# First pair of sequences taken one sequence at a time, with its normalization on VectorE and another set of identity products on TensorE

### What is the reference?

```python
def fenwick_mask(T):
    m = np.zeros((T, T), dtype=bool)
    for i in range(T):
        ...
        step = 1
        while i - step >= 0:
            m[i, i - step] = True
            step *= 2
    m &= np.tril(np.ones((T, T), dtype=bool))
    return jnp.asarray(m)

def attn(x, W_qkv, b_qkv, W_proj, b_proj):
    B, T, C = x.shape                     # 16, 512, 128
    qkv = (x @ W_qkv + b_qkv).reshape(B, T, 3, H, Dh)     # H 16, Dh 8
    q, k, v = jnp.transpose(qkv, (2, 0, 3, 1, 4))
    attn = jnp.einsum('bhtd,bhsd->bhts', q, k) * Dh ** -0.5
    attn = jax.nn.softmax(jnp.where(mask, attn, -jnp.inf), axis=-1)
    out = jnp.einsum('bhts,bhsd->bhtd', attn, v)
    return jnp.transpose(out, (0, 2, 1, 3)).reshape(B, T, C) @ W_proj + b_proj

def ffn(x, W_r, W_k, W_v, mu_r, mu_k):
    x_prev = x shifted by one token, zeros first
    xr = mu_r * x + (1.0 - mu_r) * x_prev
    xk = mu_k * x + (1.0 - mu_k) * x_prev
    k_act = jnp.square(jax.nn.relu(xk @ W_k.T))
    return jax.nn.sigmoid(xr @ W_r.T) * (k_act @ W_v.T)

x = x + layernorm(attn(layernorm(x)))
x = x + layernorm(ffn(layernorm(x)))
```

### What does the change do?

Before, the fill is two ordinary slots: the first takes statistics of both sequences of pair 0, gets the coefficients of both at once on GpSimd, and ScalarE normalizes them, after it has waited for all small weights, loaded its table and copied two transposed weights. After, every engine has a `begin()` of its own for the first pair. GpSimd works out the coefficients of each sequence by itself, VectorE normalizes both sequences, the preparation of the projection on VectorE is cut in two (the bias rows go to the slot after), the weights of the feed-forward part are transposed later on TensorE, ScalarE copies them later, and w_proj is loaded ahead of them with semaphores for each set of weights. ScalarE runs one small Tanh as its first activation. An identity product now has 128 columns and not 256. Sixteen stand at the very start instead of 6 wide ones, 30 instead of 11 wide ones stand before the transposes of the first pair's probabilities, and some stand between the steps of the fill. In the first drain slot there are 12 and 8 narrow ones instead of 6 and 3 wide ones.

```diff
...
-            slot((0, 0), None, None)
-            slot((0, 1), (0, 0), None)
+        first = (0, 0)
+
+        def schedule(engine, begin, slot):
+
+            begin()
...
             load_batches((0, 0))
-            sp.dma_start(w_qkv[:, :], W_qkv).then_inc(w_loaded, 16)
+            sp.dma_start(w_qkv[:, :], W_qkv).then_inc(wqkv_loaded, 16)
+            sp.dma_start(w_proj[:, :], W_proj).then_inc(wproj_loaded, 16)
             for n, w in enumerate((W_r, W_k, W_v)):
-                sp.dma_start(w_ffn[:, n, :], w).then_inc(w_loaded, 16)
-            sp.dma_start(w_proj[:, :], W_proj).then_inc(w_loaded, 16)
+                sp.dma_start(w_ffn[:, n, :], w).then_inc(wffn_loaded, 16)
             load_batches((0, 1))
...
+            def first_coef1(s):
+
+                at = slice(s, s + 1)
+                pool.wait_ge(mv_ready["ln1"], s + 1)
+                nc.gpsimd.tensor_tensor(veps["ln1"][:, at, :], mv["ln1"][:, at, :, 1], eps_col[:, at, :], ALU.add).then_inc(first_step, 1)
+                nc.gpsimd.tensor_tensor(negm1[0][:, at, :], mv["ln1"][:, at, :, 0], minus_one[:, at, :], ALU.mult).then_inc(first_step, 1)
+                pool.wait_ge(first_step, 3 * s + 2)
+                nc.gpsimd.tensor_tensor(rstd["ln1"][:, at, :], veps["ln1"][:, at, :], minus_half[:, at, :], ALU.pow).then_inc(first_step, 1)
+                pool.wait_ge(first_step, 3 * s + 3)
+                nc.gpsimd.tensor_tensor(shift["ln1"][:, at, :], negm1[0][:, at, :], rstd["ln1"][:, at, :], ALU.mult).then_inc(first_coef, 1)
+
+            def begin():
+                first_coef1(0)
+                first_coef1(1)
+                nc.gpsimd.tensor_scalar(negm1_c[0][:, :, :], mv["ln1"][:, :, :, 0], -C ** -0.5, EPS_SHARE, ALU.mult, ALU.add)\
+                  .then_inc(first_coef, 1)
+                slot((0, 1), first, None)
...
+
+            def prepare_bias_rows():
+
+                dve.wait_ge(wp_step, 6)
                 nc.vector.tensor_copy(bp_part[:, 0, :], bp_c[:, :]).then_inc(bp_step, 1)
...
+            def first_normalize(s):
+
+                dve.wait_ge(first_coef, s + 1)
+                for j in range(NJ):
+                    last = nc.vector.tensor_scalar(xn[s][:, j, :], x_sb[0][:, s, j, :], rstd["ln1"][:, s, j:j + 1],
+                                                   shift["ln1"][:, s, j:j + 1], ALU.mult, ALU.add)
+                last.then_inc(xn_ready, 1)
+
+            def begin():
+                statistics_x(first, 0)
+                statistics_x(first, 1)
+                first_normalize(0)
+                first_normalize(1)
+                prepare_projection()
+                slot((0, 1), first, None)
...
                 if f:
                     statistics_x(f, 1)
-                    if not b:
-                        prepare_projection()
+                    if not c:
+                        prepare_bias_rows()
...
             act.dma_start(bp_all[:, :], b_proj.rearrange("(a c) -> a c", a=1).broadcast_to([P, C])).then_inc(mixes_loaded, 16)
-            act.wait_ge(wT_ps, 1)
-            act.wait_ge(mixes_loaded, 64)
-            for n, w in ((1, wk_t), (2, wv_t)):
-                nc.scalar.activation(w[:, :], ff_ps[:, n, :], ACT.Copy)
-
-            def prepare_gate_weights():
-
+
+            def prepare_ffn_weights():
+
+                act.wait_ge(wT_ps, 1)
+                for n, w in ((1, wk_t), (2, wv_t)):
+                    nc.scalar.activation(w[:, :], ff_ps[:, n, :], ACT.Copy)
                 act.wait_ge(mu_ready, 1)
                 nc.scalar.activation(wr_cur[:, :], ff_ps[:, 0, :], ACT.Copy, scale=mu_col[:, 0:1])
...
-                if f and not b:
-                    prepare_gate_weights()
...
+            def begin():
+                act.wait_ge(pool_const, 1)
+                nc.scalar.activation(th[0][:, 0, 0:1], ident2[:, 0:1], ACT.Tanh)
+                act.wait_ge(mixes_loaded, 64)
+                transposed_x(first, 0)
+                keys(first, 0)
+                transposed_x(first, 1)
+                keep_x(first)
+                keys(first, 1)
+                values(first, 0)
+                prepare_ffn_weights()
+                slot((0, 1), first, None)
...
             def keep_clock(free, n):
 
                 for _ in range(n):
-                    nc.tensor.matmul(free, ident, ident2[:, :], start=True, stop=True)
-
-            pe.wait_ge(pool_const, 8)
-            keep_clock(at_ps[1][:, 0:2, :], 6)
-            pe.wait_ge(w_loaded, 80)
-            for n in range(3):
-                last = nc.tensor.transpose(ff_ps[:, n, :], w_ffn[:, n, :], ident)
-            last.then_inc(wT_ps, 1)
+                    nc.tensor.matmul(free, ident, ident, start=True, stop=True)
+
+
+            def transpose_ffn_weights():
+                pe.wait_ge(wffn_loaded, 48)
+                for n in range(3):
+                    last = nc.tensor.transpose(ff_ps[:, n, :], w_ffn[:, n, :], ident)
+                last.then_inc(wT_ps, 1)
...
-                    keep_clock(sc_ps[:, 0:2, :], 6)
+                    keep_clock(sc_ps[:, 0, :], 12)
                 if c:
                     transpose_x1(c, 0)
                 if c and not b:
-                    keep_clock(sc_ps[:, 0:2, :], 3)
+                    keep_clock(sc_ps[:, 0, :], 8)
...
                     transpose_x1(c, 1)
                 if b:
-                    if not c:
-                        keep_clock(at_ps[1][:, 0:2, :], 11)
                     transpose_probabilities(b)
...
+            def begin():
+                free = at_ps[1][:, 0, :]
+                pe.wait_ge(pool_const, 1)
+                keep_clock(free, 16)
+                transpose_x(first, 0)
+                keep_clock(free, 2)
+                pe.wait_ge(wqkv_loaded, 16)
+                keys(first, 0)
+                queries(first, 0)
+                pe.wait_ge(k_ready, 1)
+                transpose_x(first, 1)
+                keep_clock(free, 2)
+                keys(first, 1)
+                transpose_ffn_weights()
+                pe.wait_ge(k_ready, 2)
+                values(first, 0)
+                pe.wait_ge(pool_const, 8)
+                scores(first, 0, 0)
+                keep_clock(free, 3)
+                scores(first, 0, 1)
+                queries(first, 1)
+                scores(first, 0, 2)
+                keep_clock(free, 7)
+                scores(first, 1, 0)
+                keep_clock(free, 4)
+                scores(first, 1, 1)
+                scores(first, 1, 2)
+                pe.wait_ge(v_ready, 1)
+                values(first, 1)
+                keep_clock(free, 30)
+                transpose_probabilities(first)
+                keep_clock(free, 5)
+                add_values(first, 0, PV_POOL, 0, start=True)
+                add_values(first, 0, PV_DVE, 0)
+                pe.wait_ge(v_ready, 2)
+                transpose_x((0, 1), 0)
+                add_values(first, 0, PV_POOL, 1)
...
```

More of the change, by code:

```diff
@@ L146, in attention_ffn_block @@
         out_free = [sem(f"out_free{i}") for i in range(2)]
-        w_loaded, mixes_loaded = sem("w_loaded"), sem("mixes_loaded")
+        wqkv_loaded, wproj_loaded, wffn_loaded = sem("wqkv_loaded"), sem("wproj_loaded"), sem("wffn_loaded")
+        mixes_loaded = sem("mixes_loaded")
+        first_step, first_coef = sem("first_step"), sem("first_coef")
         pool_const, wT_ps = sem("pool_const"), sem("wT_ps")
@@ L200, in halves @@
             return q * 4 + (2 * par + h + 1)
-        def schedule(engine, slot):
-            slot((0, 0), None, None)
-            slot((0, 1), (0, 0), None)
+        first = (0, 0)
+        def schedule(engine, begin, slot):
+            begin()
             with engine.Fori(1, PAIRS // 2) as q:
@@ L337, in coef1 @@
                 nc.gpsimd.tensor_scalar(negm1_c[par][:, :, :], mv["ln1"][:, :, :, 0], -C ** -0.5, EPS_SHARE, ALU.mult, ALU.add)
-                scale("ln1", pairs(pair), slice(0, 2), mv["ln1"][:, :, :, 1], eps_col).then_inc(rstd_ready["ln1"], 1)
-                pool.wait_ge(rstd_ready["ln1"], pairs(pair))
+                scale("ln1", pairs(pair) - 1, slice(0, 2), mv["ln1"][:, :, :, 1], eps_col).then_inc(rstd_ready["ln1"], 1)
+                pool.wait_ge(rstd_ready["ln1"], pairs(pair) - 1)
                 nc.gpsimd.tensor_tensor(shift["ln1"][:, :, :], negm1[par][:, :, :], rstd["ln1"][:, :, :], ALU.mult)\
                   .then_inc(coef_ready["ln1"], 1)
+            def first_coef1(s):
[13 more added lines that the diff above has]
+                slot((0, 1), first, None)
             def coef2(pair, s):
@@ L433, in slot @@
                     residual1(b, 1)
-            schedule(pool, slot)
+            schedule(pool, begin, slot)
         @block.vector
@@ L449, in prepare_projection @@
                 nc.vector.memset(bp_rows[:, :, :], 0.0).then_inc(bp_step, 1)
+                dve.wait_ge(wproj_loaded, 16)
                 dve.wait_ge(mixes_loaded, 64)
-                dve.wait_ge(w_loaded, 80)
```

(27 more changed lines are left out.)

### What did one profiled run look like?

The page is one execution under the profiler, slowest core; times in us unless marked ns, Lnnn a source line. Parts: engine busy times, 40 slices in busy tenths (PEclk is TensorE's granted clock), DMA queues, the critical chain, the costliest instruction groups (busy, mean ns, idle before and its releaser), DMA issues.

```text
span 340.6 us, 6346 instructions
## 1 busy us (share of the span) xinstructions
PE 283.9 (83%) x2040; PEld 214.1 (63%) x2055; DVE 266.8 (78%) x685; ACT 245.6 (72%) x693; POOL 246.4 (72%) x343
## 2 busy tenths in 40 slices
PE   5667679979997899899996999789978997897660
PEld 4332568569864787498745884588647873787540
DVE  4488858798988988889889897989889878891141
ACT  0530236897699778977898689977997789658961
POOL 4100496649995999689986999599959996697514
PEclk9779959989999999979999999999999999999995
DMA  6011001200031003100300011100010011000101
GB/s 172 13 63 64 0 0 61 66 2 1 19 106 64 0 0 123 62 0 0 123 30 32 0 62 62 62 0 35 27 62 0 1 63 62 2 1 3 62 0 62
DMA packets 7216, 13.31 MB, mean 39 GB/s; under 512 B 1312, under 2 KB 2080, under 8 KB 7200
## 3 DMA queue, kind: packets, MB, share of 16 engines
q1 hardware_dynamic: 5216, 8.85, 7.4%
q10 hardware_dynamic: 1984, 4.26, 3.4%
HBM read 4.72 MB, written 4.19 MB: 26 GB/s over the span
## 4 chain that ended last, share of the span: by engine, by line
POOL 51%; ACT 16%; PE 13%; DVE 10%; issue 6%; DMA 2%; POOLq 1%; ACTq 0%; DVEq 0%
POOL pv L240 25%; POOL ln_rstd L329 8%; ACT xn L713 5%; ACT xn L624 5%; POOL prob L368 5%; PE at_ps L848 3%; POOL ln_rstd L346 3%; POOL x L385 3%; DVE total L524 2%; ACT yn L627 2%; POOL ln_rstd L354 2%; DMA bp_all<-in_L_attn_b_proj 2%; PE sc_ps L824 2%; PE xk_ps L805 2%; DVE qk L506 2%
## 5 line engine op out<-in xcount | busy, mean ns | idle before, releaser
L506 DVE SCALAR_TENSOR_TENSOR qk<-q_ps,b_col,k_sb 128x512 f32<-128x512 f32 (+2 forms) x192 | 102.2, 608 | 17.7 <-PE q_ps L811 17.7
L240 POOL TENSOR_TENSOR pv<-probT,v_sb 128x512 f32<-128x512 f32 (+2 forms) x118 | 98.6, 870 | 2.3 <-ACT probT L664 2.3
L848 PEld LDWEIGHTS at_ps<-ident,pv 128*128 128x128 f32 x640 | 74.0, 143 | 18.5 <-issue 9.4
L848 PE MATMUL at_ps<-ident,pv 128*128 128x128 f32 x640 | 82.3, 276 | 1.8 <-POOL pv L240 1.8
L368 POOL TENSOR_TENSOR prob<-prob,inv 128x640 f32<-128x640 f32 x16 | 24.7, 1546 | 35.9 <-DVE inv L527 35.3
L231 DVE TENSOR_TENSOR pv<-sc_ps,v_sb 128x512 f32<-128x512 f32 x64 | 40.0, 676 | 4.3 <-PE sc_ps L833 3.9
L824 PE MATMUL sc_ps<-qk,head_sum 128*32 128x512 f32 (+1 forms) x384 | 38.0, 526 | 2.2 <-DVE qk L506 2.2
L624 ACT ACTIVATE un<-u,ln_shift,ln_rstd 128x128 f32<-128x128 f32 x64 | 26.4, 483 | 8.8 <-POOL ln_shift L362 8.8
L346 POOL TENSOR_TENSOR ln_rstd<-ln_var,minus_half 128x4 f32<-128x4 f32 x16 | 16.3, 1019 | 22.5 <-ACT xn L713 22.5
L329 POOL TENSOR_TENSOR ln_rstd<-ln_veps,minus_half 128x4 f32<-128x4 f32 (+1 forms) x24 | 30.0, 1249 | 1.9
L870 PE MATMUL xk_ps<-wr_cur,xe 128*128 128x128 f32 x128 | 27.4, 298 | 4.7 <-ACT v_sb L654 3.9
(11 more groups left out here) (96 smaller groups left out, 582.9 us busy)
## 6 DMA issues: line engine op xcount, KB each, us to landing
x_sb<-in_L_attn_x SPq DMA_DIRECT2D x16, 256.0 KB, 2.9
x_res<-x_sb ACTq DMA_DIRECT2D x8, 512.0 KB, 2.9
out<-o_sb SPq DMA_DIRECT2D x7, 512.0 KB, 2.8
out<-o_sb SPq DMA_DIRECT2D x2, 256.0 KB, 2.0
w_qkv<-in_L_attn_W_qkv SPq DMA_DIRECT2D x1, 192.0 KB, 3.9
w_ffn<-in_L_ffn_W_r SPq DMA_DIRECT2D x1, 64.0 KB, 4.2
bp_all<-in_L_attn_b_proj ACTq DMA_DIRECT2D x1, 64.0 KB, 6.3
w_ffn<-in_L_ffn_W_k SPq DMA_DIRECT2D x1, 64.0 KB, 4.5
```

The costliest lines, as they stand in the source:

```text
L240: last = eng.tensor_tensor(pv[s][:, n, js:js + blocks, :].rearrange("p j (h d) -> p (j h) d", d=DH), probT[s][:, w, jt * H:(jt + blocks) * ...
L506: last = nc.vector.scalar_tensor_tensor(qk[s][:, n, jt, pt], q_ps[:, jt, pt], b_col[:, 0:1], k_sb[s][:, js, ps], ALU.add, ALU.mult)
L848: last = nc.tensor.matmul(at_ps[s][:, jt, :], pv[s][:, m, js, :], ident2[:, P - a:2 * P - a], start=start and m == groups[n][0] and jt == ...
```

### What were the times without the change?

| | |
|---|---|
| time of the profiled execution | 342.36 us |
| its span in the profile | 340.6 us |
| TensorE busy | 283.9 us (83%) |
| VectorE busy | 266.8 us (78%) |
| ScalarE busy | 245.6 us (72%) |
| GpSimd busy | 246.4 us (72%) |
| granted TensorE clock, mean of the span | 0.953 |
| granted clock, 15 to 20 us | 0.62 |
| granted clock, 30 to 40 us | 1.00 |
| granted clock, 45 to 50 us | 0.55 |
| granted clock, 280 to 330 us | 1.00 |
| softmax of the first pair starts (VectorE, mx) | 33.33 us |
| last transfer of a small weight lands (bp_all) | 8.66 us |
| score products of the second pair start (VectorE, qk) | 52.46 us |

### What did the forecast say?

The prediction took a serial chain in the fill, up to the second pair's score products at 52.46 us, as the bound. 338.4 minus 6.1 (earlier second score block) minus 0.3 (clock after softmax) gave 332.0 us, range 329.5 to 334.4.

### What happened to the run time?

New time over old: 0.9851, so faster.

| | before | after |
|---|---|---|
| median, 4 runs each | 339.38 us | 335.25 us |
| lowest to highest | 338.12 to 340.46 us | 334.81 to 335.49 us |
| profiled execution | 342.36 us | 335.49 us |
| its span | 340.6 us | 333.7 us |
| its mean granted clock | 0.953 | 0.983 |

The ratio is 0.9851, with a 95% interval of 0.9812 to 0.989: 1.5% faster. The medians differ by 4.1 us and the two traces by 6.9 us. That these two numbers are not the same is what most of this study is about. In 25 further runs on one chip the kernel before had a median of 340.57 us (338.2 to 343.2).

A forecast was written before the change was run, and what follows sets the result against it.

The forecast's parts named there:

- the first term of the sum: Fill, second score block: starts near 20.1 instead of 26.18 us, 6.1 us earlier, taken from 338.4 us.
- the first score block at 12.4 us: Fill, first pair on VectorE: first block of score products starts at about 12.4 us, 5.3 us earlier.
- the second near 20.1: Fill: second score block starts near 20.1 us, no longer held by keys and queries (0.88 us idle before).
- bound by VectorE's own order: Before the first score block: VectorE's normalizations and shortened projection preparation (some 2 us) end after TensorE's keys and queries.
- the queries, forecast for 11.5 us: Fill, TensorE at the upper clock: transposes, keys and queries ready at about 11.5 us.
- The 0.3 us for the clock after the softmax: Transposes of the first pair's probabilities: 1.3 to 1.5 instead of 1.94 us at the upper clock, counted as 0.3 us.
- GpSimd hides a part: At the transposes of the probabilities: GpSimd's power hides part of the clock's gain, leaving 0.3 us counted.
- up to 1.5 us as possible: Stretch after the softmax: the clock staying up, where it was 0.55, could gain up to 1.5 us.
- The 30 identity products: TensorE's softmax wait: 30 narrow products at 0.22 us take 6.7 us, ending just before the probabilities come.
- the feared overrun to 338 us: Softmax wait: clock falls, 30 products take 13.4 us, overrun by some 5.5 us; about 338 us; within 1% had 0.07.
- The bias rows on VectorE: VectorE's wait for the transposes of the probabilities: the 2.4 us of bias rows move there and cost nothing.
- The drain: End of the kernel: the clock is already 1.00 there, so the change gains nothing.

### Why was the prediction right in its direction and too large in its size?

**What was forecast, and what came.** 332.0 us in a range of 329.5 to 334.4 was forecast, a gain of 6.4 us over the median of 338.4. The change measured 335.25 us, 4.1 us under its 339.38 of before. The kernel became faster, by 1.5% (ratio 0.9851, 0.9812 to 0.989). As a share of the time before, 1.9% was forecast in a range of 1.2 to 2.6%, and 1.5% lies in it. The absolute time lies 0.85 us above its range, and the four runs before had a median that was itself 0.98 us above the 338.4 from which the forecast started.

**The main cause of the measured gain is a shorter chain in the fill, in two shares of about the same size.** One is the order of the work: with the new order and the old identity products the kernel took 337.94 us where the old kernel took 340.57. The other is TensorE's clock: with the old order and identity products in the fill's waits it took 338.25 us, its clock at 1.00 from 10 to 50 us in the trace. These are 2.6 and 2.3 us, together 4.9, and the whole change, at 335.25, is 5.3 us under that median of 25 runs (the 335.25 is from another set of runs, in which it is 4.1 us under its own kernel before). The loop and the drain gave nothing: from the last maximum to the end it is 52.7 us in both traces.

**The step that was mis-sized is the first term of the sum, "338.4 - 6.1 - 0.3".** The 6.1 us, the earlier start of the second score block, were read off an execution of the old kernel that took 342.36 us, 4 us more than the median they were taken from. In that execution the granted clock was 0.66 over 10 to 20 us and again over 40 to 50 us, and keys, queries and transposes on the fill's path ran at half speed (the product for the first keys took 2.07 us with the queries waiting behind it; after, 1.10). Its last small weight also landed late, at 8.66 us, which held the normalization for 0.6 us. An execution of the same old kernel with the clock at 1.00 from 10 to 30 us took 338.17 us; its second score block starts at 22.43 us, and only 2.0 us ahead of that is the 20.40 us of the change. So against this fastest execution of the old kernel the change is worth 2.7 us of span (336.4 to 333.7), against the traced one 6.9 us, and against the median something between. The median of three runs was low as well: later, 25 runs had 340.57 us. The profile before had shown the discrepancy: 342.36 us for the profiled execution, 338.12 and 338.40 for two of three runs. A saving read at the lower clock must be taken from the time of an execution at the lower clock.

**As a forecast of the traced pair the path was nearly right.** It gave the first score block at 12.4 us (12.16 came), the second near 20.1 (20.40), and 6.4 us of gain in all (6.9). It had the first block bound by VectorE's own order; in the trace TensorE's queries came last, 0.18 us behind VectorE, so the two chains were nearly even and the queries, forecast for 11.5 us, ended at 12.1. The second block, forecast to be free, was not quite: VectorE waited 0.61 us for its queries, which on TensorE stood behind score sums and identity products and started at 19.24 us.

**The 0.3 us for the clock after the softmax were too few.** Between the softmax (5.8 us earlier) and the second pair's first score block (6.9 us earlier) the traced gain grew by 1.1 us. The 0.3 us were counted for the transposes of the probabilities, which took 1.53 instead of 1.94 us. These brought nothing: GpSimd's first product of probabilities and values comes 11.0 us after the softmax's start before and 11.1 after, behind GpSimd's own coefficients in both. The forecast had said that GpSimd hides a part; it hid all. The 1.1 us came behind that, up to the second pair's score block (8.1 us before, 7.0 after), where the stretch that had run at a clock of 0.55 ran at 1.00 and TensorE's first group of sums took 1.53 instead of 2.82 us. The forecast had named up to 1.5 us as possible, so the clock was the right cause, at the wrong step.

**What was forecast to cost nothing cost nothing.** The 30 identity products took 6.86 us (6.7 forecast) and ended at 35.3 us, 0.7 us before the probabilities came; the clock did not fall, so the feared overrun to 338 us did not come. The bias rows on VectorE ended at 38.07 us, 0.6 us after the transposes that they were to hide behind; VectorE then still had 2.65 us of idle before the second pair's score block, so they were not on the path. The drain changed nothing.

**What in the order carries its share.** With the clock up in both, the new kernel's first score block is 2.66 us earlier than the old one's (12.16 against 14.82). The normalization starts 2.27 us earlier (7.48 against 9.75 us), since GpSimd no longer waits for the second sequence, raises four columns instead of eight (1.02 against 1.66 us) and does one small operation later; four blocks take 1.13 us on VectorE against 1.65 on ScalarE. With the normalization put back on ScalarE alone the kernel took 336.09 us and the traced first score block came 0.64 us later, so VectorE brings 0.6 to 0.8 us. With the coefficients of both sequences worked out together it took 338.95 us, 0.9906 of the old kernel on its chip, where the whole change took 0.9851 of it on its own: 3.7 us more by plain medians, 1.9 us by the ratios. The trace, of the slowest of seven runs, has 1.9 us of delay and 2.2 us more from the clock, which was at 0.50 after TensorE had waited from 7.9 to 10.5 us. And it all needs ScalarE's table in place: without the small Tanh at the start, the load of 1.28 us stands ahead of the copy of the first transposes, the first score block comes 1.36 us later, and the kernel took 0.9897 of the old kernel's time (337.87 us). In the old kernel the load itself was on the path only in the traced execution with the late weight; in the fast one it ended before the coefficients came.

The Trainium skill says in "ScalarE: Activation LUTs", section "What ACT_TABLE_LOAD costs", that the load measures about 1283 ns and that a switch with its drain comes to about 2.66 us. The trace agrees with the first figure (1.28 us); the copy behind the load started 1.35 us later only, 1.30 us after the start of the load, so for this load, before which ScalarE had nothing to do, the second figure doesn't hold.

**Why the old kernel has no one time.** Nine of 10 runs took 338.17 to 342.92 us, the tenth 343.72, with a mean granted clock of 0.972 in the fastest and 0.946 in one of 342.92 us; two traces have the lower clock at different places of the same fill. With identity products in the waits and the old order the 10 runs lie within 1.1 us, and the four runs of the whole change within 0.7 us. What sets the place at which the clock falls is not shown by any run here: in the first trace of the old kernel TensorE idled for 2.26 us before the first transposes and the clock fell to 0.50 at about 12 us, and in the second it idled for 2.50 us at the same step and the clock stayed at 1.00. When the small weights land differs too, and was worth 0.6 us between the two traces. The Trainium skill says in "TensorE: Matmul & The Clock Gate", section "What's actually happening", that the gate's observation runs freely and does not start anew with a kernel, so that the point of change differs between runs. The spread agrees with that; no run tested it by itself.

### What carries over to other kernels?

Before a saving is read off a trace, compare that execution's own time and granted clock with the median of the runs: if TensorE waits in the fill, the trace may be of an execution at the lower clock, and the saving is then worth less in the others (here 6.9 us against one trace of the old kernel and 2.7 against another). Identity products in the waits of a serial stretch buy steadiness as well as speed, and they should be set anew when another engine's step moves: 1.9 us of delay on GpSimd cost 4.1 us on the path in the traced execution, the slowest of seven. In a fill, let the first item start its chain by itself, and put one-time costs such as the table load before the first data arrive.

### What was not expected?

- One unchanged kernel varied by 4.8 us over nine of 10 runs on one core (338.17 to 342.92 us), four times the spread with the waits filled (1.1 us over 10). Its first three times had shown 2.2 us.
- The lower clock also comes in the loop: the traced run with the products alone had 0.66 from 285 to 290 us, after 5 us in which TensorE was busy for 3.0 (the old kernel's first trace has such 5 us too, and no fall behind them), and its way from the last maximum to the end took 53.8 us instead of 52.7. The products of the fill don't guard against that.
- The two shares seem to add up: 1.0% for the order (0.9898) and 0.8% for the products (0.9917), against 1.5% for both (0.9851, with an interval that reaches to 1.9%). How far they overlap the noise doesn't tell.
